# Second attention by single batches, and an indexed close of the routing

### Which function is being tuned?

```python
# end of layer 0: each token goes to 4 of 32 experts (128 -> 96 -> 128)
router_logits = x @ gate_w.T
scores = jax.nn.sigmoid(router_logits.astype(jnp.float32))
_, topk_ids = jax.lax.top_k(scores + e_bias[None, :], K)
topk_w = jnp.take_along_axis(scores, topk_ids, axis=1)
topk_w = topk_w / jnp.sum(topk_w, axis=1, keepdims=True)
...
a = jax.nn.silu(g) * u * combine[:, :, None].astype(x.dtype)
out = jnp.einsum('tei,eih->th', a, w2)
# layer 1: 16 heads of 64
x = x + _L1_xattn_ref(_layernorm(x, axis=-1), ctx_1024, ctx_1024, ..., mask, mask, mask)
Q = (queries @ Wq).reshape(b, nq, H, HD).transpose(0, 2, 1, 3) * ind_q[:, None, :, None]
scores = jnp.einsum('bhqd,bhkd->bhqk', Q, K) / jnp.sqrt(jnp.float32(HD))
attn = jax.nn.softmax(scores, axis=-1)
...
out = jnp.einsum('bhqk,bhkd->bhqd', attn, V)
return out.transpose(0, 2, 1, 3).reshape(b, nq, H * HD) @ Wo
```

### Which lines change?

In the second attention each batch is added up, has its statistics taken, is normalised, transposed and projected by itself, two steps apart, in place of groups of four with a long start ahead of the steps. A projection item makes four of the eight 128-wide parts for 128 tokens, in place of one part for 512 tokens. The keys and values of the second group are loaded after the first maxima's product. In the routing, the 32 stores of zero rows that two queues issued from registers are replaced by two indexed DMAs of GpSimd, issued after the last group's first batch of scatters: each has 128 rows of 16 KB, out of a tile that ScalarE fills with zeros in group 6. The last split of weights moves up by one group. The packing of each token's row numbers moves from the routing's end into the expert stage, and the first eight expert tiles are loaded ahead of the last weights.

```diff
-    rel = s % 8
-    g = (s + 10) // 8
-
-    def fills(group, names):
-        return [(n[0], (group, int(n[1:] or 0))) for n in names.split()] if 0 <= group < G else []
-
-    heads = {0: "q1", 1: "q2", 2: "q3", 3: "q4", 4: "q6", 5: "q7"}
-    group = s // 8 + 1
-    if s == -18:
-        tail += fills(0, "x q0 q1 q2 q3 q4 q5 q6 q7")
-    if group >= 1:
-        head += fills(group, heads.get(rel, ""))
-        if rel == 3:
-            tail += fills(group, "q5")
-    if s // 8 + 2 >= 1:
-        if rel == 6:
-            tail += fills(s // 8 + 2, "x")
-        if rel == 7:
-            tail += fills(s // 8 + 2, "q0")
-    if s % 2 == 0 and 0 <= s - 4 < 2 * B:
-        head.append(("out", (s - 4) // 2))
-    if s % 2 == 0 and 0 <= s + 2 < 2 * B:
-        tail.append(("nmt", (s + 2) // 2))
+    if s % 2 == 0:
+        if 0 <= s - 4 < 2 * B:
+            head.append(("out", (s - 4) // 2))
+        if 0 <= s + 4 < 2 * B:
+            head.append(("q", ((s + 4) // 2, 1)))
+        if 0 <= s + 2 < 2 * B:
+            tail.append(("nmt", (s + 2) // 2))
+    elif 0 <= s + 5 < 2 * B:
+        head.append(("x", (s + 5) // 2))
+        tail.append(("q", ((s + 5) // 2, 0)))
     if 0 <= s - 2 < 2 * B:
         tail.append(("att", s - 2))
     for kind, lag in (("y", 13), ("l", 14), ("m", 17)):
         if s >= lag and (s - lag) % 8 == 0 and (s - lag) // 8 < G - 1:
...
+                if g == 1:
+                    sp.wait_ge(s_mm, 1)
...
-                    pe.wait_ge(s_xhat, n[0] + 1)
-                    for t in range(GB):
-                        last_ = nc.tensor.transpose(o[:, t * P:(t + 1) * P], xhat[:, t, :], ident[:])
+                    pe.wait_ge(s_xhat, n + 1)
+                    last_ = nc.tensor.transpose(o[:, 0:P], xhat[:, n % 2, :], ident[:])
                 elif kind == "q":
-                    await_free(("x", (n[0], 0)))
+                    await_free(("x", n[0]))
                     w_hi, w_lo = w["wq"]
-                    cols = slice(n[1] * P, (n[1] + 1) * P)
-                    nc.tensor.matmul(o, w_hi[:, cols], x_hi[:, :], start=True, stop=False)
-                    nc.tensor.matmul(o, w_hi[:, cols], x_lo[:, :], start=False, stop=False)
-                    last_ = nc.tensor.matmul(o, w_lo[:, cols], x_hi[:, :], start=False, stop=True)
+                    for i in range(4):
+                        cols, part = slice((4 * n[1] + i) * P, (4 * n[1] + i + 1) * P), o[:, i * P:(i + 1) * P]
+                        nc.tensor.matmul(part, w_hi[:, cols], x_hi[:, :], start=True, stop=False)
+                        nc.tensor.matmul(part, w_hi[:, cols], x_lo[:, :], start=False, stop=False)
+                        last_ = nc.tensor.matmul(part, w_lo[:, cols], x_hi[:, :], start=False, stop=True)
...
+            def statistics(b):
+                dve.wait_ge(s_whole, b + 1)
+                nc.vector.bn_stats(stats[:, :], x_all[:, b * D:(b + 1) * D]).then_inc(s_stats, 1)
+                dve.wait_ge(s_stats, b + 1)
+                if b >= 2:
+                    dve.wait_ge(s_xhat, b - 1)
+                nc.vector.bn_aggr(meanvar[:, b % 2, :], stats[:, :]).then_inc(s_mv, 1)
...
-                b = combined1(s)
-                if b is not None:
-                    combine(b)
-                if s % 8 == 4 and 1 <= (s + 12) // 8 < G:
-                    statistics((s + 12) // 8)
+                if s % 2 == 1 and 0 <= (s + 7) // 2 < B:
+                    combine((s + 7) // 2)
+                    statistics((s + 7) // 2)
...
+            def normal(b):
+                pool.wait_ge(s_mv, b + 1)
+                nc.gpsimd.tensor_tensor(vareps[:, :], meanvar[:, b % 2, 1:2], const["eps"][:, :], ALU.add).then_inc(s_var, 1)
+                pool.wait_ge(s_var, b + 1)
+                nc.gpsimd.tensor_tensor(invdev[:, :], vareps[:, :], const["power"][:, :], ALU.pow).then_inc(s_rstd, 1)
+                pool.wait_ge(s_rstd, 2 * b + 1)
+                nc.gpsimd.tensor_tensor(rstd[:, :], invdev[:, :], mask[:, b:b + 1], ALU.mult).then_inc(s_rstd, 1)
+                pool.wait_ge(s_rstd, 2 * b + 2)
+                if b >= 2:
+                    bank, n = place[("x", b - 2)]
                     pool.wait_ge(s_full[bank], n + 1)
-                for t in range(GB):
-                    last_ = nc.gpsimd.tensor_scalar(xhat[:, t, :], x_all[:, (g * GB + t) * D:(g * GB + t + 1) * D],
-                                                    meanvar[:, t, 0:1], rstd[:, t:t + 1], ALU.subtract, ALU.mult)
-                last_.then_inc(s_xhat, 1)
+                nc.gpsimd.tensor_scalar(xhat[:, b % 2, :], x_all[:, b * D:(b + 1) * D], meanvar[:, b % 2, 0:1], rstd[:, :],
+                                        ALU.subtract, ALU.mult).then_inc(s_xhat, 1)
...
-            for b in range(GB + 1):
-                for k in range(K0):
-                    fetch(b, k)
-            normal(0)
             for s in range(FIRST, LAST):
-                g, at = divmod(s + 21, 8)
-                if 1 <= g < G:
-                    for k in (0, 1) if at % 2 == 0 else (2, 3):
-                        if g * GB + at // 2 > GB:
-                            if k % 2 == 0 and 0 <= s - 1 < NP:
-                                pool.wait_ge(s_max, min(s + LM1, NP))
-                            elif 0 <= s - 1 < NP:
-                                pool.wait_ge(s_att, s)
-                            fetch(g * GB + at // 2, k)
-                if s % 8 == 5 and 1 <= (s + 11) // 8 < G:
-                    normal((s + 11) // 8)
+                if s % 2 == 0 and 0 <= (s + 6) // 2 < B:
+                    normal((s + 6) // 2)
+                b = (s + 10) // 2
+                if 0 <= b < B:
+                    for k in (0, 1) if s % 2 == 0 else (2, 3):
+                        if k % 2 == 0 and 0 <= s - 1 < NP:
+                            pool.wait_ge(s_max, min(s + LM1, NP))
+                        elif 0 <= s - 1 < NP:
+                            pool.wait_ge(s_att, s)
+                        fetch(b, k)
...
-        def zero_pads(engine, first):
-            engine.wait_ge(s_listed, 1)
-            bases = [engine.alloc_register(f"pad{first}_{n}") for n in range(4)]
-            for e in range(4 * first, E0, 8):
-                engine.reg_load(bases, pad_row[0:1, e:e + 4])
-                for base in bases:
-                    at = engine.snap(base, min_val=0, max_val=E0 * STRIDE - TILE)
-                    engine.dma_start(half_rows(rows_x[bass.ds(at, TILE), :]), zeros[:, :, :]).then_inc(s_zero, 16)
...
                     ranks(g)
+                    if g == G - 1:
+                        pe.wait_ge(s_sum, 2 * G)
+                        for quarter in range(4):
+                            last = nc.tensor.matmul(PAD_COUNT[E0 * quarter:E0 * quarter + E0, :], so_far[:, G, :], ones16[:, 0:1],
+                                                    start=True, stop=True, tile_position=(0, E0 * quarter))
+                        last.then_inc(s_pad, 1)
...
+                    if g == 6:
+                        act.wait_ge(s_parted, 6)
+                        nc.scalar.activation(blank.rearrange("p (n c) -> p n c", c=4 * D),
+                                             zeros[:, :, :].rearrange("p j c -> p (j c)").unsqueeze(1).broadcast_to(
+                                                 [P, WINDOW // 2, 4 * D]), ACT.Copy).then_inc(s_blank, 1)
...
+                    if g == G - 1:
+                        dve.wait_ge(s_pad, 1)
+                        nc.vector.tensor_tensor(pad_at[:, :], PAD, PAD_COUNT.broadcast_to([P, 2]), ALU.add).then_inc(s_pad, 1)
...
-                dve.wait_ge(s_parted, 5)
-                after(nc.vector.scalar_tensor_tensor(shift[:, :], EBASE, -1.0, CNT[:, 96:96 + E0], ALU.mult, ALU.add))
-                after(nc.vector.tensor_tensor(packed[:, :, :], slot[:, :, :], shift[:, :].unsqueeze(1).broadcast_to([P, B, E0]),
-                                              ALU.add))
-                after(nc.vector.scalar_tensor_tensor(packed[:, :, :], slot[:, :, :], 0.0, packed[:, :, :], ALU.is_gt, ALU.mult))
-                for b in range(B):
-                    last_ = nc.vector.max(packed8[:, b, :], packed[:, b, :])
-                after(last_)
-                nc.vector.tensor_copy(chosen["row"][:, :, :], packed8[:, :, 0:K0])
+                nc.vector.scalar_tensor_tensor(shift[:, :], EBASE, -1.0, CNT[:, 96:96 + E0], ALU.mult, ALU.add)
...
+                        if g == G - 1 and t == 1:
+                            pool.wait_ge(s_pad, 2)
+                            pool.wait_ge(s_blank, 1)
+                            for n in range(2):
+                                nc.gpsimd.indirect_dma_start(rows_x, bass.IndirectOffsetOnAxis(ap=pad_at[:, n:n + 1], axis=0),
+                                                             blank, None).then_inc(s_padded, 16)
...
-                sp.wait_ge(s_zero, 16 * (E0 + 1))
                 routed = E1 * I1
+                sp.wait_ge(s_zero, 16)
```

(122 more changed lines are left out.)

32 lines of the change are left out of this document (4 added, 28 removed).

### What did one profiled run look like?

The page is one execution under the profiler, slowest core; times in us unless marked ns, Lnnn a source line. Parts: engine busy times, 40 slices in busy tenths (PEclk is TensorE's granted clock), DMA queues, the critical chain, the costliest instruction groups (busy, mean ns, idle before and its releaser), DMA issues. The chain is left out here.

```text
span 1213.4 us, 27323 instructions
## 1 busy us (share of the span) xinstructions
PE 907.5 (75%) x10334; PEld 690.6 (57%) x10334; DVE 722.6 (60%) x1774; ACT 567.9 (47%) x930; POOL 610.4 (50%) x582
## 2 busy tenths in 40 slices
PE   3478888755666565099991348989888888998898
PEld 1357666542222222099991037777777777887565
DVE  3567776625677556255553457667666776664665
ACT  1157777746565464066661123433333343333554
POOL 1258897754677664234445755354453631111454
PEclk9999999957787877599996669989898999999999
DMA  5221222017549555867767311332414233000001
GB/s 168 75 66 55 66 80 70 2 39 275 201 184 292 221 216 194 239 187 200 204 175 265 133 29 48 141 90 92 144 37 161 69 110 105 38 2 1 19 18 36
DMA packets 112064, 144.03 MB, mean 119 GB/s; under 512 B 14325, under 2 KB 93090, under 8 KB 105794
## 3 DMA queue, kind: packets, MB, share of 16 engines
q1 hardware_dynamic: 74050, 110.81, 27.1%
q0 software_dynamic: 8192, 16.79, 4.6%
q10 hardware_dynamic: 29696, 14.68, 4.2%
HBM read 76.60 MB, written 65.40 MB: 117 GB/s over the span
## 5 line engine op out<-in xcount | busy, mean ns | idle before, releaser
L940 POOL DMA_INDIRECT fetched_a<-rows_y,chosen_row x128 | 122.7, 958 | 170.8 <-DVE att_a L833 119.9
L1497 POOL DMA_INDIRECT rows_x<-rows_r,index_r x128 | 133.7, 1044 | 80.8 <-DVE index_r L1401 43.9
L450 POOL TENSOR_TENSOR p_lo_a<-probs_a,p_hi_a 128x1024 f16<-128x1024 f32 x64 | 136.0, 2130 | 44.8 <-ACT p_hi_a L313 44.8
L640 PEld LDWEIGHTS psum<-v_x_a,probs_a 128*128 128x128 f32 x1024 | 125.3, 197 | 3.4 <-issue 0.3
L640 PE MATMUL psum<-v_x_a,probs_a 128*128 128x65 f32 x1024 | 126.1, 278 | 0.0
L1675 POOL TENSOR_TENSOR h_lo_t<-hidden_t,h_hi_t 96x512 f16<-96x512 f32 x48 | 55.4, 1153 | 94.3 <-ACT h_hi_t L1643 94.3
L818 DVE TENSOR_REDUCE negmax_a<-psum 128x8 f32<-128x1024 f32 x64 | 78.2, 1222 | 19.2 <-remote 8.6
L312 ACT ACTIVATE probs_a<-psum 128x1024 f32<-128x1024 f32 x64 | 65.7, 1026 | 34.1 <-PE psum L170 34.0
L359 DVE TENSOR_REDUCE negmax_a<-psum 128x8 f32<-128x1024 f32 x64 | 77.7, 1215 | 4.1 <-PE psum L186 3.9
L691 PE MATMUL psum<-wo,att_t_a 128*128 128x128 f32 x512 | 63.9, 278 | 8.3 <-ACT att_t_a L752 5.8
L691 PEld LDWEIGHTS psum<-wo,att_t_a 128*128 128x128 f32 x512 | 60.6, 192 | 15.8 <-DVE comb_t L808 4.7
(11 more groups left out here) (366 smaller groups left out, 2952.3 us busy)
## 6 DMA issues: line engine op xcount, KB each, us to landing
values<-v_out_r SPq DMA_DIRECT2D x16, 1040.0 KB
v_x_a<-values SPq DMA_DIRECT2D x16, 1040.0 KB
keys<-k_out_r SPq DMA_DIRECT2D x16, 1024.0 KB
listed_t<-rows_x SPq DMA_DIRECT2D x96, 128.0 KB, 2.4
rows_y<-result_t ACTq DMA_DIRECT2D x48, 256.0 KB, 2.4
k_a_a<-keys SPq DMA_DIRECT2D x16, 512.0 KB
k_b_a<-keys SPq DMA_DIRECT2D x16, 512.0 KB
q_pad_a<-narrow_q SPq DMA_DIRECT2D x64, 64.0 KB
```

Of the source, the lines that this page charges most:

```text
L450: nc.gpsimd.tensor_tensor(p_lo[:, s % RING0, :], probs[:, s % NPR, :], p_hi[:, s % RING0, :], ALU.subtract).then_inc(s_plo, 1)
L640: last_ = nc.tensor.matmul(PV[:, part, i * (HD + 1):(i + 1) * (HD + 1)], probs[:, s % 3, lane(part, i)], v_x[:, par, b % GB, h, :], start= ...
L940: nc.gpsimd.indirect_dma_start(fetched[:, b % NF1, k, :], None, rows_y, bass.IndirectOffsetOnAxis(ap=chosen["row"][:, b, k:k + 1], axis=0) ...
L1497: nc.gpsimd.indirect_dma_start(rows_x, bass.IndirectOffsetOnAxis(ap=index[:, g * GB + t, k:k + 1], axis=0), rows[:, g % 2, t, :, :].rearra ...
```

### What were the times without the change?

| | |
|---|---|
| time, median of 3 (lowest to highest) | 1216.16 us (1211.12 to 1217.06) |
| profiled execution: time, span | 1215.17 us, 1213.4 us |
| busy share: PE, DVE, ACT, POOL | 75%, 60%, 47%, 50% |
| mean granted TensorE clock | 0.894 |
| L1497, rows scattered | x128, 133.7 us busy, 1044 ns each |
| L940, rows gathered | x128, 122.7 us busy, 958 ns each |
| L729, queries' upper part on ACT, 128x512 | x64, 598 ns each |
| L803, queries' lower part on DVE, 128x512 | x64, 684 ns each |

### What was predicted before the run?

The prediction saw TensorE standing still at two seams, before and after the expert stage, neither bound by arithmetic. From 1216 us it took 7 for routing and 21 for the second attention (25 less 4), giving 1188 us, range 1173 to 1204.

### Did it help?

The edit saved 1.2% of the run time.

| | before | changed |
|---|---|---|
| time, median (lowest to highest) of 11 runs each | 1217.06 us (1210.26 to 1220.32) | 1204.97 us (1193.08 to 1211.48) |
| ratio, 95% interval | | 0.9883 [0.9847, 0.9919] |
| profiled execution: span | 1213.4 us | 1203.9 us |
| mean granted TensorE clock | 0.894 | 0.899 |

The kernel became 1.2% faster, 12 us of median, or 14 us by the ratio; 28 us were forecast, and the time lies a microsecond above the range's upper end of 1204.

A forecast was written before the change was run, and what follows sets the result against it.

The forecast's parts named there:

- the opening: Start of the second attention: first scores near 37 us after the first gather, where it was 62; gain 25 us.
- 4 us charged for the steps: Steady stage of the second attention: projections of batches 1 to 3 move in, about 1.3 us each, plus single transposes.
- 7 us forecast in the routing: End of routing, before the experts: first expert transpose 10 us earlier, less 3 us charged for ScalarE's zeros; net 7 us.
- holding back the second group's keys: Start of the second attention: these keys leave the gathers' way; counted within the 25 us gain, without its own size.
- the close: End of routing: two indexed stores, packing moved, first tiles ahead of weights; first expert transpose near 503 us, 10 us gained.
- the fill: Routing's sixth group: ScalarE writes 128x8192 zeros in some 8 us, of which 3 us were charged.
- the new place of the weights' loads: Start of the experts: first four tiles go ahead of the weights; counted within the 10 us gain, no cost charged.

### Why was the prediction right in its direction and wrong in its size?

The change made the kernel 12 us faster (0.9883 of before) and not 28. The main cause of the measured gain is the earlier opening of the second attention: with queries made by single batches the first product with the values comes 46.5 us after the first gather, where it came 77.4 us after it. With the new attention alone, under the old routing, the kernel took 0.9924 of before, [0.9886, 0.9962], 9 us less. By the traces 30.9 us are gained at the opening, and 17 of them are paid back in the steps, since the additions, normalisations and queries that had been done ahead of the steps are now done in them, up to the stage's end. The routing's part is a draw. Term by term, 25 us forecast at the opening were 31, 4 us charged for the steps were 17, and 7 us forecast in the routing were none: 28 forecast, some 14 found by the traces, 12 to 14 measured.

**The opening was right in its mechanism, and the gain there was forecast a little low.** The forecast was that the first scores wait for three single batches and not for twenty gathers and four normalised batches, 37 us after the first gather and not 62. It was 31.2 us. The old kernel needed no more than 10.3 us from its first gather to the first addition, and the changed one 10.0 us: holding back the second group's keys, which the prediction counted too, did next to nothing for the first rows; no run isolates it. The old kernel's twenty gathers started 1.25 us apart, one behind the other.

**The step that failed was the price of what goes back into the steady stage.** The prediction charged 4 us: TensorE's 1.3 us for the projections of each of batches 1 to 3, the only ones that it saw moving into the steps. They measured 17 us. The table has the time of the attention's parts in seven profiles; steps are counted from 0, two for a batch, and timed by VectorE's first operation on the product with the values. In the three columns of steps half of the time that TensorE was granted 1.2 GHz is taken off, because that came to anything from 0 to 28 us in a stretch, differently in each execution; that assumes that TensorE sets the pace, and is an estimate, good to some 0.3 us. The first column is as measured.

| kernel | first gather to step 0 | steps 0-6 | 6-46 | 46-58 |
|---|---|---|---|---|
| before | 77.4 | 33.4 | 249.8 | 66.8 |
| old attention, last group without queries | 79.5 | 33.0 | 246.5 | 60.6 |
| changed | 46.5 | 35.6 | 255.1 | 76.7 |
| changed attention, old routing | 46.5 | 35.2 | 254.9 | 76.6 |
| changed, zeros filled by GpSimd | 46.9 | 35.2 | 256.2 | 76.3 |
| changed, last four batches without queries | 46.5 | 35.5 | 252.9 | 68.3 |
| changed, last four batches without any preparation | 45.2 | 36.1 | 255.6 | 64.3 |

- Steps 46 to 58 lose 9.9 us. The old kernel had ended its additions at step 44 and its queries at step 53, and its last steps held nothing but attention, 5.0 us each; the changed one adds until step 55. Without the queries of the last four batches the twelve steps take 68.3 us, without any preparation of them 64.3; the old attention without its last queries needs 60.6. So the 9.9 us are 4.0 us for gathers, additions and normalisation of four batches that lay earlier before, 3.7 us that are probably the two batches ahead of them (3.0 of these are TensorE's work, where four batches' queries have 6.5), and 2.2 us because queries of four single batches cost 8.4 us and those of a group 6.2.
- Steps 6 to 46 lose 5.3 us, some 0.3 us a batch, and steps 0 to 6 lose 2.2 us. In steps 6 to 46 it is TensorE's own work and not its waits, which between 770 and 1000 us sum to 25.8 us before and 26.7 us after. Windows over steps 6 to 46 (busy us and matmuls of PE, clock, DMA share, GB/s), before and changed:

```profile
759.64:1019.63 259.99, 231.02 (x2980) 0.96 0.30 102
```

```profile
736.61:996.77 260.16, 230.59 (x3332) 0.98 0.30 104
```

Of these stretches 20.5 us before and 10.2 us after were at 1.2 GHz. With half of that taken off as above, TensorE worked 221 us before and 226 us after, and stood idle 29 us in both; the other profiles have 220 us of work with the old attention and 226 to 227 with the new one. A batch's projections are now 24 matmuls of 128 columns and were 6 of 512, 360 more in these steps. They start 56 ns apart, where those of 512 columns started 216 ns apart; over 20 batches that makes 1 us of the 5, and the rest isn't located.

The price of a batch's preparation was taken from TensorE's instructions. It should have been taken from the profile before, as the difference between a steady step, 6.2 us at full clock, and a step that has no preparation, 5.0 us in the last ones; times the steps that get it now and had none. For nine to eleven late steps this estimate gives 11 to 13 us, where 9.9 were lost. The 5 us of steps 6 to 46 it would not have given.

**Routing was forecast as 7 us gained (10 for the close, less 3 for the fill) and is a draw:** with the changed routing under the old attention the kernel took 1.0008 of before, [0.9959, 1.0057]. Two steps failed here: the fill was priced too low, and the new place of the weights' loads was not priced at all. By the traces the routing has three terms, which sum to nothing.

- The close gave what was forecast, 10 us: from the last group's row numbers to the first expert transpose 31.4 to 31.6 us in four profiles with the changed routing against 40.7 to 40.9 us in three with the old one, 9.4 us less.
- ScalarE's fill of the tile of zeros was charged 3 us and cost 5.5 us in the wait that it causes: 8.1 us passed from the masking of the last group's context to its copy, and 2.5 us with GpSimd filling the tile. Its length, 7.02 us, had been seen rightly (8 us), but ScalarE goes through its list in order, and the fill stood directly ahead of the copy that the last group waits for, while VectorE stood idle for 7.9 us. With GpSimd filling the tile the whole kernel took 0.9815 of before and not 0.9883, 8 us less, between 1 and 15.
- The loads of the last weights, moved behind the first four pairs of expert tiles, cost 3.9 us that the prediction didn't see; it had counted their move as gain alone. Timeline of the changed kernel at the experts' start:

```profile
515.59 0.46 SPq L1519 DMA_DIRECT2D raw_last_t<-L_ffn_w  x1
...
519.47 1.19 SPq L1526 DMA_DIRECT2D raw_pick_t<-c_pick  x1
...
520.56 0.61 PE L1545 MATMUL psum<-ident_x,listed_t 128*128 128x128 f16 x8
...
521.36 6.92 SPq L1513 DMA_DIRECT2D listed_t<-rows_x  x9
...
524.75 0.62 PE L1545 MATMUL psum<-ident_x,listed_t 128*128 128x128 f16 x8 [1.59 <-DMA listed_t<-rows_x]
```

The eight loads are issued from 515.59 to 520.7 us, and only then the tiles of the fifth pair; its transpose waits until 524.75, and the fourth pair's projections stand behind it on TensorE. From the first expert transpose to the fourth pair's GpSimd operation it was 16.4 to 17.1 us in four profiles with the new order and 12.5 to 13.5 us in three with the old one, and the distance stays the same to the last pair. VectorE's packing, moved into the experts, costs nothing that shows: behind that wait the 44 remaining pairs take 115.5 us, beside 115.3 before. The 3.9 us are read from the traces; no run moved the loads back alone.

The rule of the Trainium skill, page "ScalarE: Activation LUTs", section "What ACT_TABLE_LOAD costs", gives an ACTIVATE with immediate scale and bias 186 ns and 0.833 ns for each element of a partition. For 8192 elements that is an estimate of 7.01 us; the trace has 7.02 us and so agrees with the page.

### What carries over to other kernels?

A start that goes by single items in place of groups is worth its latency, but what had been done ahead does not vanish: price it by the difference between a step that carries the work and one that doesn't, both in the profile before, and not by one engine's instruction times. Look at the stage's last steps, since work that used to be finished early makes them dearer. A long fill, or a batch of loads that nobody needs yet, belongs on an engine or queue that idles, not ahead of what the next tile waits for.

### What did the runs show of the hardware?

TensorE lost its full clock in the steady stage although it was busy 88% of the time. Windows of 2 us of the kernel before (PE busy us and instructions, granted clock, DMA share, GB/s; a clock of 0.50 is 1.2 GHz, 1.00 is 2.4 GHz):

```profile
802.00:804.00 2.00, 1.68 (x45) 1.00 0.03 8
804.00:806.00 2.00, 0.74 (x5) 1.00 0.66 188
806.00:808.00 2.00, 1.85 (x20) 0.57 0.77 258
808.00:810.00 2.00, 2.00 (x11) 0.50 0.95 221
...
812.00:814.00 2.00, 2.00 (x29) 0.72 0.31 123
814.00:816.00 2.00, 0.78 (x6) 1.00 0.17 55
```

The fall comes behind a stretch in which TensorE was busy 0.74 of 2 us, at the transposes of a new group, and lasts 7 us. The same happened at 860 and at 914 us, behind stretches with 0.70 and 0.69 us. Each of the three came behind the same two waits, 0.4 to 0.6 us for the normalised rows and then 1.3 us for the lower part of their transposes. A quiet stretch alone doesn't bring the fall: at 892, 946 and 996 us TensorE was busy 0.44, 0.59 and 0.31 of 2 us, waited 1.7 us at a time, and kept its full clock.

```profile
892.00:894.00 2.00, 0.44 (x5) 1.00 0.00 0
```

In the changed kernel it came at 816, 918 and 1000 us, behind 1.3, 1.5 and 0.96 us of 2. No wait of TensorE next to the fall at 806 us was longer than 1.3 us. The seven profiles had between 3 and 28 us at 1.2 GHz in steps 6 to 46, and the mean granted clock goes with the time: of the changed kernel's runs the one of 1193.93 us had 0.909 and the one of 1210.18 us had 0.891. By half of that time, an estimate, some 12 us or 1% of a run are decided there, as much as the whole change brought, and why one execution has one such fall and another four is open. The Trainium skill, page "TensorE: Matmul & The Clock Gate", section "A second HAM failure mode: psum-queue depth-cycling", reports a kernel whose clock goes up and down because TensorE idles briefly between groups of matmuls that turn through PSUM banks. The falls above also came without a long wait, but the stretches that kept the full clock in spite of longer waits show that this doesn't settle the cause, and no run here tested it.

GpSimd's memset of 128x4096 words took 3.54 us, half of ScalarE's 7.02 us for the same bytes in 16-bit elements. Two indexed stores with rows of 16 KB took GpSimd no longer to issue (0.96 and 0.95 us) than those with rows of 512 bytes, and moved 4 MB: with the scattered rows beside them the core moved 408 and 399 GB/s from 485 to 495 and from 495 to 505 us, where it had moved 254 and 275 in the same windows with the 32 plain stores.
